# Another order and other engines for the end of a quantised feed-forward

## The edit

ScalarE scales the results of tiles 0 to 2 out of PSUM into three free rows of SBUF, and GpSimd adds them to the residual; VectorE keeps only result 3. ScalarE copies both halves of the integers of tiles 1 and 2. In ScalarE's queue the squares of tile 2 go ahead of the variance of tile 3, and the squares of tile 3 ahead of the copies of tile 2. GpSimd has the rms of tile 2 ahead of the inverse deviation of tile 3. The sixteen filler matmuls ahead of tile 3's transposes are dropped, and there are ten instead of three behind tile 1's. Product t now waits for the scaling of result t-2, and the last store has a semaphore of its own.

```diff
+        y_rows = [x1n[:, :], bout_row[:, :], b2_row[:, :]]
...
                 for t in range(NT):
-                    sp.wait_ge(s_out, t + 1)
+                    if t < NT - 1:
+                        sp.wait_ge(s_out, t + 1)
+                    else:
+                        sp.wait_ge(s_out_last, 1)
                     sp.dma_start(out[t, :, :], rows[:, t, :]).then_inc(s_store, 16)
...
-                        at_least(pe, s_out, t - 1)
+                        at_least(pe, s_ydq, t - 1)
...
                 for t in range(NT):
-                    if t > 1:
+                    if t == 2:
                         awake(16, bR[0])
                     hidden_rows(t, 0)
                     hidden_rows(t, 1)
                     if t == 0:
                         pe.wait_ge(s_silu, NF * NT)
-                    awake(3, bR[0])
+                    awake(10 if t == 1 else 3, bR[0])
                     ffn_out(t, 0)
                     ffn_out(t, 1)
...
+                def integers_out(t, half):
+                    act.wait_ge(s_zqTp, 2 * t + half + 1)
                     at_least(act, s_y, t)
+                    act.activation(zqT[:, 8 * half:8 * half + 8, :].rearrange("p c n -> p (c n)"),
+                                   bO[half][:, :].bitcast(F16), ACT.Copy, bias=-F16_BASE).then_inc(s_zqT[half], 1)
+
+                def result_scaled(t):
+                    act.wait_ge(s_y, t + 1)
+                    act.wait_ge(s_dq2, t + 1)
+                    act.wait_ge(s_xb2, NT)
+                    act.wait_ge(s_xqTp, NT)
+                    act.activation(y_rows[t], bS[t % 2][:, :], ACT.Copy,
+                                   scale=lane(f2["dq"], t)).then_inc(s_ydq, 1)
...
                 silu_row(3)
-                integers_out(0)
+                integers_out(0, 0)
                 gelu(2)
                 variance(2)
+                result_scaled(0)
                 gelu(3)
-                integers_out(1)
+                integers_out(1, 0)
+                integers_out(1, 1)
+                squares(2)
                 variance(3)
-                squares(2)
-                integers_out(2)
+                result_scaled(1)
                 squares(3)
-                integers_out(3)
+                integers_out(2, 0)
+                integers_out(2, 1)
+                result_scaled(2)
+                integers_out(3, 0)
...
+                def result_added(t):
+                    pool.wait_ge(s_ydq, t + 1)
+                    pool.tensor_tensor(rows[:, t, :], rows[:, t, :], y_rows[t], ALU.add).then_inc(s_out, 1)
...
                 inverse_deviation(2)
+                result_added(0)
+                hidden_rms(2)
                 inverse_deviation(3)
-                hidden_rms(2)
                 hidden_integers(2)
+                result_added(1)
                 hidden_rms(3)
                 hidden_integers(3)
+                result_added(2)
...
                 hidden_factors(1)
-                result(0)
                 centred(2)
                 normed(2)
-                integers_out(1)
                 normed_maxima(2)
-                result(1)
                 centred(3)
                 hidden_factors(2)
                 normed(3)
-                integers_out(2)
                 normed_maxima(3)
-                result(2)
                 hidden_factors(3)
                 integers_out(3)
                 result(3)
```

More of the change, by code:

```diff
@@ L216, in build @@
                                                                           "s_qz", "s_dq2"))
-        s_inv_sw = sem("s_inv_sw")
+        s_inv_sw, s_ydq, s_out_last = sem("s_inv_sw"), sem("s_ydq"), sem("s_out_last")
         s_zq, s_zqTp, s_zqT, s_y, s_out = ([sem("s_zq_pool"), sem("s_zq_dve")], sem("s_zqTp"), [sem("s_zqT_act"), sem("s_zqT_dve")],
@@ L754, in squares @@
                     junk_uses["squares"] += 2
-                def integers_out(t):
-                    act.wait_ge(s_zqTp, 2 * t + 1)
+                def integers_out(t, half):
+                    act.wait_ge(s_zqTp, 2 * t + half + 1)
                     at_least(act, s_y, t)
-                    act.activation(zqT[:, 0:8, :].rearrange("p c n -> p (c n)"), bO[0][:, :].bitcast(F16), ACT.Copy,
-                                   bias=-F16_BASE).then_inc(s_zqT[0], 1)
+                    act.activation(zqT[:, 8 * half:8 * half + 8, :].rearrange("p c n -> p (c n)"),
[7 more added lines that the diff above has]
+                                   scale=lane(f2["dq"], t)).then_inc(s_ydq, 1)
                 def silu_row(t):
@@ L1217, in result @@
                     dve.scalar_tensor_tensor(rows[:, t, :], bS[t % 2][:, :], lane(f2["dq"], t), rows[:, t, :],
-                                             ALU.mult, ALU.add).then_inc(s_out, 1)
+                                             ALU.mult, ALU.add).then_inc(s_out_last, 1)
                 dve.memset(ones[:, :], 1.0).then_inc(s_consts, 1)
```

## The computation

```python
def bitlinear158(x, w, b):
    xq = act_quant(rms_norm(x))        # 127 / max|x| per row, rounded
    wq = weight_quant(w)               # -1, 0, 1 times a scale
    return jnp.einsum('bsd,od->bso', xq, wq) + b
...
h = jax.nn.silu(bitlinear158(x, w1, b1))       # 512 -> 2048
h = jax.nn.gelu(h, approximate=False)
h = layer_norm(h, ln_g, ln_b)
return bitlinear158(h, w2, b2)                 # 2048 -> 512
...
x = x + jnp.tanh(g_xattn[0]) * _L0_xattn_ref(_layernorm(x), ctx, pos, pos, Wq, Wkv, Wout, bout)
x = x + jnp.tanh(g_ffn[0]) * _L0_ffn_ref(_layernorm(x), w1, b1, ln_g, ln_b, w2, b2)
```

## Baseline

| | |
|---|---|
| median of 3 runs | 194.44 us (193.75 to 194.61) |
| the profiled execution's own time | 194.31 us |
| span of its slowest core | 192.5 us |
| spans of the 8 cores | 192.5, 189.0, 190.0, 192.5, 190.6, 190.0, 190.7, 190.3 us |
| mean granted TensorE clock of each | 0.973, 0.980, 0.982, 0.973, 0.990, 0.989, 0.990, 0.990 |
| busy: TensorE, VectorE, ScalarE, GpSimd | 159.1, 130.5, 122.1, 93.2 us |

### One profiled run, no edit

The page is one execution under the profiler, slowest core; times in us unless marked ns, Lnnn a source line. Parts: engine busy times, 40 slices in busy tenths (PEclk is TensorE's granted clock), DMA queues, the critical chain, the costliest instruction groups (busy, mean ns, idle before and its releaser), DMA issues.

```text
span 192.5 us, 3507 instructions; the slowest of 8 cores (189.0 to 192.5 us)
## 1 busy us (share of the span) xinstructions
PE 159.1 (83%) x1345; PEld 90.8 (47%) x1345; DVE 130.5 (68%) x244; ACT 122.1 (63%) x143; POOL 93.2 (48%) x120
## 2 busy tenths in 40 slices
PE   0189899997999999886997969999989684969993
PEld 0133457755544564443655535443463451457771
DVE  4892953794468978696289905655988978599511
ACT  2070269559893871968697775799999999406020
POOL 3500690057911893968906940728737732321220
PEclk9999999999999999999999999999999996696999
DMA  7997999996000000000000532000000010010101
GB/s 181 257 316 274 393 259 267 313 357 228 0 5 0 3 2 0 3 0 0 3 0 3 218 104 119 0 0 0 3 0 0 2 53 5 0 54 0 54 4 54
DMA packets 4328, 17.03 MB, mean 88 GB/s; under 512 B 844, under 2 KB 844, under 8 KB 2776
## 3 DMA queue, kind: packets, MB, share of 16 engines
q1 hardware_dynamic: 4168, 16.80, 27.1%
q10 hardware_dynamic: 144, 0.00, 0.0%
HBM read 15.76 MB, written 1.05 MB: 87 GB/s over the span
## 4 chain that ended last, share of the span: by engine, by line
PE 44%; ACT 19%; DVE 18%; issue 8%; POOL 8%; DMA 2%; ACTq 0%; POOLq 0%; DVEq 0%
PE bank L282 15%; PE bank L501 7%; DVE neg_max L1077 6%; PE bank L509 4%; ACT stage L726 4%; PE bank L408 3%; PE bank L360 3%; PE bank L347 3%; POOL rope_mem L898 3%; ACT xn_mem L743 2%; ACT L726 2%; DMA posT<-in_pos 2%; PE bank L488 2%; ACT stage L721 2%; ACT pv_mem L703 1%
## 5 line engine op out<-in xcount | busy, mean ns | idle before, releaser
L703 ACT ACTIVATE pv_mem<-bank,e_scale 128x1024 f32<-128x1024 f32 x16 | 17.8, 1114 | 12.7 <-PE bank L388 12.6
L1077 DVE TENSOR_REDUCE neg_max<-bank 128x8 f32<-128x1024 f32 x16 | 19.6, 1222 | 9.3 <-PE bank L360 9.3
L509 PE MATMUL bank<-identf 128*128 128x128 f32 x178 | 23.7, 284 | 0.0
L509 PEld LDWEIGHTS bank<-identf 128*128 128x128 f32 x178 | 21.9, 196 | 0.8
L898 POOL TENSOR_TENSOR rope_mem<-rope_mem 128x512 f32<-128x512 f32 x8 | 10.0, 1273 | 21.9 <-DVE rope_mem L1065 21.9
L501 PE MATMUL bank<-w2T,zqT_mem 128*128 128x512 bf16 x64 | 17.7, 440 | 3.5 <-ACT zqT_mem L759 3.5
L282 PE MATMUL bank<-Wq_sb,xT 128*128 128x512 f32 x32 | 19.0, 714 | 1.6 <-ACT xT L676 1.6
L282 PE MATMUL bank<-Wkv_sb,cT 128*128 128x512 f32 x32 | 16.8, 620 | 0.8 <-DVE neg_max L1077 0.8
L282 PE MATMUL bank<-Wo_sb,aT 128*128 128x512 f32 x32 | 16.8, 620 | 0.0
L476 PE MATMUL bank<-w1T,xqT 128*128 128x512 bf16 x64 | 16.6, 382 | 0.0
L882 POOL TENSOR_SCALAR stage<-stage,sw 128x2048 f32<-128x2048 f32 x7 | 14.3, 2058 | 0.2
(11 more groups left out here) (198 smaller groups left out, 365.7 us busy)
## 6 DMA issues: line engine op xcount, KB each, us to landing
stage<-in_w1T SPq DMA_DIRECT2D x4, 1024.0 KB, 15.3
stage<-in_w2T SPq DMA_DIRECT2D x3, 1024.0 KB, 26.5
rows<-in_x SPq DMA_DIRECT2D x4, 256.0 KB, 10.0
Wq_sb<-in_Wq SPq DMA_DIRECT2D x1, 1024.0 KB, 6.9
Wkv_sb<-in_Wkv SPq DMA_DIRECT2D x2, 512.0 KB, 9.9
Wo_sb<-in_Wout SPq DMA_DIRECT2D x1, 1024.0 KB, 20.3
w2T<-in_w2T SPq DMA_DIRECT2D x1, 1024.0 KB, 28.6
stage<-in_ln_g SPq DMA_DIRECT2D x1, 1024.0 KB, 5.7
```

Of the source, the lines that this page charges most:

```text
L509: pe.matmul(where[:, 0:P], identf[:, :], identf[:, :], start=True, stop=True)
L703: act.activation(probs[j % 2], shifted_octet, ACT.Exp, scale=e_scale[:, t:t + 1]).then_inc(s_exp, 1)
L1077: dve.tensor_reduce(neg_max[:, 8 * j:8 * j + 8], score_octet.rearrange("p i (a n) -> p (i a) n", n=P), AX_X, ALU.max, negate=True).then_in ...
```

## A guess before measuring

The prediction took VectorE and the order of TensorE's queue to bound the kernel. Its terms, 1.5 + 3.57 - 0.3 = 4.8 us, cut to 4.7 for the other cores, gave 189.7 us, range 187.6 to 192.4.

## On the chip

New time over old: 0.9866, so faster.

The kernel after takes 191.77 us (191.50 to 192.18, 4 runs) against 194.53 us before: a ratio of 0.9866, 95% interval 0.9832 to 0.9900, or 2.8 us less. The forecast was 189.7 us, 4.8 us less than before. The profiled execution of the kernel after took 192.18 us, with spans from 188.1 to 190.4 us. Times are medians; a ratio is taken over all the executions and need not be the quotient of two medians. Executions in which the cores of one half of the chip lay over 1% behind the others at a lower granted clock are left out (three of the 36 of the kernel before in the experiments, none of the other kernels').

The account below looks back on a forecast made before the run.

Parts of the forecast that it names:

- VectorE waits for slow products, and its work stands behind the waits: Product 1 at 6.37 us: VectorE waits 2.34 us, with tiles 2 and 3 behind; 1.87 us more before result 2.
- Factors of tile 2 at about 168: VectorE's factors of tile 2, with its results, copies and waits moved away: at about 168 instead of 170.89.
- Tile 3 is normed by about 172.5: VectorE's norming of tile 3 done by about 172.5, its integers ready near 177.5, ahead of need.
- Product 2 ends near 179 instead of 180.5: Tile 3's squares end near 173.5, ScalarE's second copy of tile 2 near 175.5; product 2 ends 1.5 us earlier.
- The filler is gone, 3.57 us on the chain: Dropping the sixteen fillers between product 2 and tile 3's transposes takes 3.57 us off the chain.
- 3.57 less 0.3: Filler gain of 3.57 us, less about 0.3 net for ScalarE scaling result 2 ahead of tile 3's first copy.
- The unfavourable case: Missing filler and later copies lower the clock; products 2 and 3 take 6.37 instead of 3.63 us: 195.2 us.

## Afterwards

### Why the prediction had the direction right and the gain too large

**The main cause of the measured 2.8 us** (194.53 to 191.77) is that VectorE no longer waits in its queue for the product of tile 1 (product 1; product t multiplies the integers of tile t by `w2T`), whose duration hung on TensorE's clock. In the profiled execution of the kernel before, two of the eight cores ran that product in 6.3 to 6.4 us, where four others took 3.8, after 3.47 us of idle TensorE, and what stood behind the wait for it came later: on the slowest core it was 36.51 us from the start of product 0 to result 3, where a core with a quick product 1 took 34.92, 1.6 us less. (VectorE had waited 2.34 us, but GpSimd did a small step for the rms in that time, in 0.19 us; on the quick core the same step fell beside VectorE's centring and took 2.33. So the loss was smaller than the wait.) The slowest core is the metric. With nothing changed in the kernel before but ten fillers instead of three ahead of that product, the time fell to 192.44 us, some 1.8 us less; executions of the kernel before in which no core's mean clock fell to 0.973, as it had on those two, took 192.33 to 192.66. With the new order the product's clock doesn't matter: with three fillers again instead of the change's ten, it ran in 5.3 to 6.0 us on every core, and the kernel took 192.10 us.

**The remaining 0.7 us** is the balance of two larger terms. Against an undisturbed core of the kernel before, product 2 ends 2.8 us later (28.87 against 26.09 us after the start of product 0), and from there to result 3 it takes 3.5 us less (5.34 against 8.83). The moves of work between the engines' queues were only measured together, so what each is worth stays open.

**"VectorE waits for slow products, and its work stands behind the waits": right.** The step was read from the slowest core, with a product 1 of 6.37 us. The prediction said that other cores had less to lose, but took off only 0.1 us for that; an undisturbed core gained 0.7 us where the sum gave 4.8.

**"Factors of tile 2 at about 168": right.** They began at 168.40, after a wait of 0.73 us for GpSimd's rms steps, of which one took 2.17 us beside VectorE's centring.

**"Tile 3 is normed by about 172.5": wrong by 1.9 us, and this is a mis-sized term.** The norming, VectorE's scaling of the centred row by the inverse deviation, ended at 174.35. The factors came 0.4 us late. From their start to the end of the norming the prediction left 4.5 us, where the kernel before took 4.9 (1.73 us of factors and rounding, then 3.21 of norming beside GpSimd's rounding): another 0.4. The remaining 1.0 is that the change also puts GpSimd's addition of result 1 beside the norming, which then took 4.22 us. With the addition moved behind tile 3's integers the norming took 3.21 us, and the kernel 190.37 us.

**"Product 2 ends near 179 instead of 180.5": the step that failed.** It ended at 181.84, 1.3 us later than before instead of 1.5 earlier. Of the missing 2.8 us, 1.7 is the clock (5.31 us for the product instead of 3.63). The other 1.1 us is the start. ScalarE's squares of tile 3 wait for the late norming, and its copies of tile 2 stand behind the squares: they began at 175.45 and not at 173.5. The prediction had allowed 5.5 us from there to the product's end, 0.8 more than the 4.7 that it takes at the full clock (1.06 to its start, then 3.63), and that hid part of the delay. The prediction took a full clock for product 2 and kept a lower one for the unfavourable case, though its own times left TensorE idle for about 2 us there (transposes and short fillers done near 172.5, the first copied half near 174.5): the idle time was 3.58 us, and the product took 5.31 us and not 3.63. With sixteen fillers in that gap it took 3.63 us, and the kernel 190.27 us. The Trainium skill, in "TensorE: Matmul & The Clock Gate", section "Part 1: The HAM clock gate", says that "the default state is throttled, and activity releases the throttle"; these traces agree, with a granted clock of 0.70 after the gap and of 1.00 with fillers in it.

**"The filler is gone, 3.57 us on the chain": right in the sum, wrong as a cause.** From the end of product 2 to result 3 the kernel after takes 5.3 us where it took 8.8, so 3.5 us less; 3.57 less 0.3 was forecast. But in the kernel before the sixteen fillers ran beside a chain that ended within 0.2 us of them: result 2, the factors of tile 3, GpSimd's integers. Dropped alone, they made the kernel slower (195.68 us), since TensorE then idled 3.44 us and fell back from its full clock. Put back into the new kernel, they cost 3.7 us (195.45). The 3.5 us belong to the pair: VectorE's factors of tile 3 ahead of product 2's end, and the fillers gone. The change made both moves at once, so the sum came out all the same.

**The unfavourable case**, products 2 and 3 both slow for 195.2 us, came half true. Product 2 was slow; product 3 kept the full clock (3.63 us), with TensorE busy for 5.27 of the 5.40 us before result 3. That the time still lies in the stated range, 0.6 us below its upper end, is owed to the width of the range: a step worth 1.5 us went the other way.

### What to carry to other kernels

Look at every core before reading the slowest one: where two cores stand 2 us behind the rest with a lower mean clock, part of any gain is only that they are no longer held up, and a few fillers in one gap may give most of it. A filler or a wait at the end of the chain of waits is worth its length only if the next chain ends well before it; here the next one ended within 0.2 us of it, and both had to go. Whenever work moves to another engine, ask what runs beside it and whether TensorE gets a new gap ahead of a product on the path.

### What the runs showed of the hardware

The same idle time of 3.47 us left one core's product 1 at 3.78 us and another's at 6.37 us in one execution of the kernel before. What decides between them these runs don't show; such a gap is a risk and not a certainty. So were gaps of 2.57 us: in the new kernel with the addition of result 1 moved back, one core's product 2 took 5.31 us after it and another's 3.63.

A GpSimd addition of 128x512 and VectorE's norming, which reads two tensors of SBUF, gain little from running side by side. Beside the addition of result 0 (1.27 us) the norming of tile 2 took 3.53 us where it took 2.48; beside that of result 1 the norming of tile 3 took 4.22 us where it took 3.21, and the addition itself 2.23. The Trainium skill, in "SBUF — State Buffer", section "SBUF: two separate sides", calls the port pair that the two engines share an exclusive lock, held for a whole instruction, against which the other one blocks. This trace agrees in the main: the longer of the two grew by most of the length of the other (1.05 us for 1.27), and a one-column step of GpSimd, 0.19 us elsewhere, took 2.17 us beside VectorE's centring of 2.33.
